# Both edge gathers of a two-layer graph network in groups of 128 edges, with the sorted records held on chip

## The edit

Groups are of 128 edges, taken four at a time (a quad); there are 1664 of them per layer, each with one indirect DMA of 128 rows. The sort turns a record's slot so that one partition's records of all groups are contiguous; all records are loaded once, into an on-chip tensor that both gathers use, and ScalarE copies the row numbers of a quad into a small ring for GpSimd. VectorE and TensorE read the tile numbers of a quad into registers. `gather_sum0` also turns the places with TensorE and stores them as `lo_rows`. In `gather_heads` SyncE loads the places of a quad's 512 edges to every partition (256 KB), VectorE compares them with the lane number, which gives a turned one-hot, and four matmuls of it with the tile's own scores (kept on chip) give the own scores in PSUM. ScalarE scales the gathered rows in place, and one matmul of the plain one-hot with both heads' rows sums a group. `combine` no longer turns and stores `source_score`. VectorE adds a sum to its tile for each 128 edges, in both gathers.

```diff
@@ -44,15 +44,21 @@
 assert NCHUNK * CHUNK == LANE and NCHUNK % 2 == 0
 
 
-GROUP = 256
-GB = GROUP // P
-RING = 8
-NGROUP = (EDGES + NT * (GROUP - 1)) // GROUP
-SLOTS = NGROUP * GROUP
+GROUP = P
+QUAD = 4
+RING = 4
+NGROUP = -(-((EDGES + NT * (GROUP - 1)) // GROUP) // (QUAD * RING)) * QUAD * RING
+NQUAD = NGROUP // QUAD
+SLOTS = (NGROUP + 1) * GROUP
 FILLS = 8
-FILL = -(-(SLOTS + P) // (FILLS * P))
+FILL = -(-SLOTS // (FILLS * P))
 REC = 3
-assert P * LANE - EDGES <= P
+HEAD = 64
+NCOL = NGROUP // P
+assert P * LANE - EDGES <= P and NCOL * P == NGROUP
 
 
 HD = D // 2
...
@@ -364,11 +370,16 @@
                     link(nc.vector.tensor_tensor(own[:, :, :], member[:, :, :], ranks[:, :, :], ALU.mult))
                     link(nc.vector.tensor_reduce(pos_f[:, :], own[:, :, :].rearrange("p b t -> p t b"), AX.X,
                                                  ALU.add))
+                    link(nc.vector.tensor_scalar(slot_i[:, 0, :], pos_f[:, :], -1.0, None, ALU.add))
+                    nc.vector.tensor_scalar(slot_i[:, 1, :], slot_i[:, 0, :], P - 1, None, ALU.bitwise_and)
+                    link(nc.vector.tensor_scalar(slot_i[:, 2, :], slot_i[:, 0, :], GROUP.bit_length() - 1, None,
+                                                 ALU.arith_shift_right))
                     wait_slot()
-                    nc.vector.tensor_scalar(pos_ring[:, s, :], pos_f[:, :], -1.0, None, ALU.add)
+                    nc.vector.scalar_tensor_tensor(pos_ring[:, s, :], slot_i[:, 1, :], float(NGROUP + 1),
+                                                   slot_i[:, 2, :], ALU.mult, ALU.add)
                     nc.vector.tensor_copy(rec_ring[:, s, :, :], rec[:, bass.ds(t0, CHUNK), :]).then_inc(ranked, 1)
 
-                RANK_LINKS = 7
+                RANK_LINKS = 9
 
                 dve.wait_ge(x_in, 32)
...
@@ -492,86 +503,138 @@
     with ExitStack() as ctx, stage(nc, sem) as (sem, pool_sem):
         sb = lambda n, s, d: ctx.enter_context(nc.sbuf_tensor(n, s, d))
-        X, iota, tid = c["X"], c["iota"], c["tid"]
-        rec = sb("b_rec", [P, RING, GB, REC], I32)
-        rec_f = rec[:, :, :, :].bitcast(F32)
-        rows = sb("b_rows", [P, RING, GB, D], F32)
-        spot = sb("b_spot", [P, RING, GB, P], F32)
...
+        X, iota, tid, rec, ident = c["X"], c["iota"], c["tid"], c["rec"], c["ident"]
+        rec_f = rec[:, :, :].bitcast(F32)
+        rows = sb("b_rows", [P, RING, QUAD, D], F32)
+        spot = sb("b_spot", [P, RING, QUAD, P], F32)
+        lo_rows = sb("b_lo_rows", [P, NCOL, P], F32)
+        picks = sb("b_picks", [P, RING, QUAD], I32)
...
-        LAG = 4
...
+        BANKS = 8
+        by_lane = dram["sorted_edges"][0:P * (NGROUP + 1), :].rearrange("(p g) c -> p g c", p=P)
+        turns = [range(j, min(j + QUAD, NCOL)) for j in range(0, NCOL, QUAD)]
         with nc.Block() as block:
             @block.sync
             def _(sp):
-                def load(i, k, first):
-                    if not first:
-                        sp.wait_ge(summed, i * RING + (k + 1 - RING))
-                    sp.dma_start(rec[:, k, :, :].rearrange("p e c -> p (e c)"),
-                                 dram["sorted_edges"][bass.ds((i * RING + k) * GROUP, GROUP), :].rearrange(
-                                     "(p e) c -> p (e c)", p=P)).then_inc(rec_in[k], 16)
-                each_group(sp, load)
+                sp.dma_start(rec[:, 0:HEAD, :], by_lane[:, 0:HEAD, :]).then_inc(head_in, 16)
+                sp.dma_start(rec[:, HEAD:NGROUP, :], by_lane[:, HEAD:NGROUP, :]).then_inc(rec_in, 16)
+                sp.wait_ge(lo_ready, len(turns))
+                sp.dma_start(dram["lo_rows"].rearrange("(j p) n -> p j n", p=P), lo_rows[:, :, :]).then_inc(lo_out, 16)
+                sp.wait_ge(lo_out, 16)
             @block.gpsimd
             def _(pool):
-                def gather(i, k, first):
-                    pool.wait_ge(rec_in[k], i * 16 + 16)
+                def gather(i, r, first):
+                    pool.wait_ge(picks_ready, i * RING + (r + 1))
+                    if not first:
+                        pool.wait_ge(summed, (i * RING + (r + 1 - RING)) * QUAD)
                     pool.sem_inc(turn, 1)
-                    for e in range(GB):
+                    for e in range(QUAD):
                         nc.gpsimd.indirect_dma_start(
-                            rows[:, k, e, :], None, dram["table0"][:, :],
-                            bass.IndirectOffsetOnAxis(rec[:, k, e, 2:3], 0)).then_inc(rows_in[k], 16)
-                each_group(pool, gather)
+                            rows[:, r, e, :], None, dram["table0"][:, :],
+                            bass.IndirectOffsetOnAxis(picks[:, r, e:e + 1], 0)).then_inc(rows_in[r], 16)
+                each_quad(pool, gather)
             @block.vector
             def _(dve):
-                def build(i, k):
-                    dve.wait_ge(rec_in[k], i * 16 + 16)
-                    for e in range(GB):
-                        last = nc.vector.tensor_scalar(spot[:, k, e, :], iota[:, :], rec_f[:, k, e, 0:1],
-                                                       rec_f[:, k, e, 1:2], ALU.is_equal, ALU.mult)
-                    last.then_inc(spot_ready, 1)
-                def add(i, k, very_first=False):
-                    dve.wait_ge(summed, i * RING + (k + 1))
-                    if not very_first:
-                        dve.wait_ge(added, i * RING + k)
-                    dve.sem_inc(turn, 1)
-                    t = dve.value_load(tid[0:1, bass.ds(i * RING + k, 1)], min_val=0, max_val=NT - 1)
-                    nc.vector.tensor_tensor(X[:, bass.ds(t, 1), :].rearrange("p a d -> p (a d)"),
-                                            X[:, bass.ds(t, 1), :].rearrange("p a d -> p (a d)"),
-                                            bank[k % RING][:, 0:D], ALU.add).then_inc(added, 1)
-                def step(i, k, first):
-                    build(i, k)
-                    if not first or k >= LAG:
-                        add(i, k - LAG, first and k == LAG)
-                each_group(dve, step)
-                for k in range(NGROUP % RING - LAG, NGROUP % RING):
-                    add(NGROUP // RING, k)
+                dve.wait_ge(head_in, 16)
+                def build(i, r):
+                    for e in range(QUAD):
+                        g = (i * RING + r) * QUAD + e
+                        nc.vector.tensor_scalar(spot[:, r, e, :], iota[:, :],
+                                                rec_f[:, bass.ds(g, 1), 0:1].rearrange("p a c -> p (a c)"),
+                                                rec_f[:, bass.ds(g, 1), 1:2].rearrange("p a c -> p (a c)"),
+                                                ALU.is_equal, ALU.mult).then_inc(spot_ready, 1)
+                def tiles(i, r):
+                    return [dve.value_load(tid[0:1, bass.ds((i * RING + r) * QUAD + e, 1)], min_val=0, max_val=NT - 1)
+                            for e in range(QUAD)]
+                def add(i, r, ts, very_first=False):
+                    for e in range(QUAD):
+                        g = (i * RING + r) * QUAD + e
+                        dve.wait_ge(summed, g + 1)
+                        if not (very_first and e == 0):
+                            dve.wait_ge(added, g)
+                        dve.sem_inc(turn, 1)
+                        at = X[:, bass.ds(ts[e], 1), :].rearrange("p a d -> p (a d)")
+                        nc.vector.tensor_tensor(at, at, bank[(r * QUAD + e) % BANKS][:, 0:D],
+                                                ALU.add).then_inc(added, 1)
+                def step(i, r, first):
+                    late = not first or r >= 1
+                    ts = tiles(i, r - 1) if late else None
+                    build(i, r)
+                    if late:
+                        add(i, r - 1, ts, first and r == 1)
+                for r in range(RING):
+                    step(0, r, True)
+                dve.wait_ge(rec_in, 16)
+                with dve.Fori(1, NQUAD // RING) as i:
+                    for r in range(RING):
+                        step(i, r, False)
+                add(NQUAD // RING - 1, RING - 1, tiles(NQUAD // RING - 1, RING - 1))
+            @block.scalar
+            def _(act):
+                def pick(i, r):
+                    nc.scalar.activation(picks[:, r, :], rec[:, bass.ds((i * RING + r) * QUAD, QUAD), 2],
+                                         ACT.Copy).then_inc(picks_ready, 1)
+                act.wait_ge(head_in, 16)
+                for r in range(RING):
+                    pick(0, r)
+                for b, js in enumerate(turns):
+                    act.wait_ge(lo_turned, b + 1)
+                    nc.scalar.activation(lo_rows[:, js[0]:js[-1] + 1, :].rearrange("p j n -> p (j n)"),
+                                         bank[b][:, 0:len(js) * P], ACT.Copy).then_inc(lo_ready, 1)
+                act.wait_ge(rec_in, 16)
+                with act.Fori(1, NQUAD // RING) as i:
```

(257 more changed lines are left out.)

115 lines of the change are left out of this document (10 added, 105 removed).

## What the kernel has to compute

```python
N, D, E = 6250, 256, 206250
# layer 0: weighted sum of projected neighbours
x_proj = layernorm(x) @ W.T
msgs = edge_weight[:, None] * x_proj[dst]          # one 256-wide row per edge
x = x + segment_sum(msgs, src, num_segments=N)
x = x + moe0(layernorm(x))
# layer 1: two attention heads of 128 each (xn = layernorm(x))
for head in 0, 1:
    h = xn @ Wh.T + bh
    score = (h @ ah[:128])[src] + (h @ ah[128:])[dst]
    e = exp(-where(score > 0, score, 0.2 * score))
    row_sum = segment_sum(e, src, N)
    num = segment_sum(e[:, None] * h[dst], src, N)
    out[head] = elu(num / row_sum[:, None])
x = x + concat(out)
x = x + moe1(layernorm(x))
```

## Baseline

| | |
|---|---|
| time, median of 3 executions | 8555.54 us (8553.36 to 8556.28) |
| span of the profiled execution | 9823.5 us |
| sort and first projection | slices 1 to 10 |
| `gather_sum0` | slices 10 to 20 |
| MoE 0 | slices 21 to 25 |
| `gather_heads` | slices 26 to 37 |
| MoE 1 | slices 38 to 40 |

### Profiler output for the unedited kernel

The page is one execution under the profiler, slowest core; times in us unless marked ns, Lnnn a source line. Parts: engine busy times, 40 slices in busy tenths (PEclk is TensorE's granted clock), DMA queues, the critical chain, the costliest instruction groups (busy, mean ns, idle before and its releaser), DMA issues. The chain is left out here.

```text
span 9823.5 us, 113549 instructions
## 1 busy us (share of the span) xinstructions
PE 4321.5 (44%) x16220; PEld 3308.4 (34%) x16221; DVE 4135.8 (42%) x16636; ACT 1920.3 (20%) x6348; POOL 5414.3 (55%) x5438
## 2 busy tenths in 40 slices
PE   0000000001444444444445975555555555542798
PEld 0000000000333333333334755554455444442564
DVE  6233233221333333333342356666666666654224
ACT  0000000000000000000012444444444444432233
POOL 4777777777666666666623045555555555542104
PEclk9999999999666666666667985555555555555895
DMA  3000000000333333333343235555554545563223
GB/s 112 5 5 5 4 5 5 3 1 23 86 87 88 88 88 88 87 88 86 86 81 116 75 101 119 116 117 116 115 118 118 115 112 117 118 86 132 89 64 116
DMA packets 764884, 781.04 MB, mean 80 GB/s; under 512 B 387311, under 2 KB 637469, under 8 KB 764830
## 3 DMA queue, kind: packets, MB, share of 16 engines
q0 software_dynamic: 234368, 505.44, 20.0%
q1 hardware_dynamic: 513406, 253.53, 11.4%
q10 hardware_dynamic: 17056, 21.50, 0.7%
HBM read 673.35 MB, written 106.56 MB: 79 GB/s over the span
## 5 line engine op out<-in xcount | busy, mean ns | idle before, releaser
L1569 POOL DMA_INDIRECT g_rows<-table,g_rec x1708 | 1633.5, 956 | 1335.5 <-DMA g_rec<-sorted_edges 767.1
L1675 PE MATMUL bank<-g_rows,g_scaled 128*128 128x129 f32 x6832 | 1658.0, 422 | 1329.0 <-ACT g_scaled L1660 771.6
L527 POOL DMA_INDIRECT b_rows<-table,b_rec x1708 | 1622.7, 950 | 985.3 <-issue 583.1
L295 POOL DMA_INDIRECT sorted_edges<-rec_ring,pos_ring x1612 | 1770.8, 1099 | 611.9 <-issue 490.6
L571 PE MATMUL bank<-b_rows,b_spot 128*128 128x256 f32 x3416 | 1242.6, 523 | 1945.4 <-DVE b_spot L538 685.6
L1675 PEld LDWEIGHTS bank<-g_rows,g_scaled 128*128 128x128 f32 x6832 | 1454.6, 315 | 1532.4 <-issue 1211.5
L571 PEld LDWEIGHTS bank<-b_rows,b_spot 128*128 128x128 f32 x3416 | 847.0, 264 | 2341.1 <-issue 1644.1
L1601 DVE SCALAR_TENSOR_TENSOR g_picked<-iota,g_rec,g_ss 128x128 f32<-128x128 f32 x3416 | 1025.4, 349 | 622.1 <-DMA g_ss<-source_score 332.6
L1660 ACT ACTIVATE g_scaled<-g_spot,g_e 128x128 f32<-128x128 f32 x3416 | 1090.9, 390 | 27.7
L550 DVE TENSOR_TENSOR X<-X,bank 128x256 f32 x854 | 359.9, 421 | 1676.5 <-issue 1187.5
L1271 POOL DMA_INDIRECT c_yr<-dram_made,c_pos_ring x196 | 192.3, 981 | 987.8 <-DVE c_pos_ring L1280 913.2
(11 more groups left out here) (225 smaller groups left out, 4684.8 us busy)
## 6 DMA issues: line engine op xcount, KB each, us to landing
g_ss<-source_score SPq DMA_DIRECT2D x854, 128.0 KB
e_xr<-dram_sent SPq DMA_DIRECT2D x218, 128.0 KB
dram_made<-e_xr SPq DMA_DIRECT2D x218, 128.0 KB
b_rows<-table,b_rec POOLq DMA_INDIRECT x1708
g_rows<-table,g_rec POOLq DMA_INDIRECT x1708
sorted_edges<-rec_ring,pos_ring POOLq DMA_INDIRECT x1612
dram_sent<-zeros SPq DMA_DIRECT2D x1, 14592.0 KB
b_rec<-sorted_edges SPq DMA_DIRECT2D x854, 3.0 KB
```

The lines of the kernel that those rows point to most:

```text
L295: nc.gpsimd.indirect_dma_start(sorted_edges[:, :], bass.IndirectOffsetOnAxis(pos_ring[:, s, t:t + 1], 0), rec_ring[:, s, t, :], None).then ...
L527: nc.gpsimd.indirect_dma_start(rows[:, k, e, :], None, dram["table0"][:, :], bass.IndirectOffsetOnAxis(rec[:, k, e, 2:3], 0)).then_inc(row ...
L1569: nc.gpsimd.indirect_dma_start(rows[:, k, e, :], None, dram["table1"][:, :], bass.IndirectOffsetOnAxis(rec[:, k, e, 2:3], 0)).then_inc(row ...
L1675: last = nc.tensor.matmul(bank[k][:, h * HW:(h + 1) * HW], scaled[:, k, e, h, :], rows[:, k, e, h * HW:(h + 1) * HW], start=(e == 0 and h ...
```

## Forecast, written ahead of the run

The prediction took GpSimd's indirect DMAs to bound the kernel where the change acts. From 8555 us it took 110 us for fewer gathers and 80 us for record-load stalls, giving 8365 us, range 8120 to 8600.

## Measured

The kernel now needs 10.9% more time.

The changed kernel takes 9488.7 us (9483.7 to 9491.7) against 8555.9 us: ratio 1.109, 95% interval 1.107 to 1.111, slower by 933 us. Forecast were 8365 us and a range of 8120 to 8600.

A forecast was written before the change was run, and what follows sets the result against it.

The forecast's parts named there:

- GpSimd sets the pace in the kernel before, at 1.25 us per gather of 128 rows: Both gathers: GpSimd's indirect DMAs bound the kernel; 1708 gathers at a 1.25 us pitch make 2135 us for each layer.
- The stalls on record loads belong mostly to the recorded execution: Stalls on record loads (767.1 us in the second gather) mostly belong to the recorded execution, 1268 us longer than the time.
- 44 gathers fewer per layer and the rest of the stalls are worth 110 + 80 = 190 us: GpSimd in both gathers: 88 x 1.25 = 110 us saved by fewer gathers, 80 us by record loads going.
- the second term: GpSimd's waits for record loads: 80 us saved, counted as what remains of that stall without recording.
- VectorE needs about 4.4 us per quad, with under 1 us for tile numbers and waits, and stays under GpSimd's 5.0 us: VectorE per quad: 1.4 us one-hots, 0.3 scores, 1.7 additions, under 1 tile numbers and waits; about 4.4 against GpSimd's 5.0.
- The strongest way to the other side, VectorE at 5.6 us per quad and 8865 us: Both layers: VectorE's four chained additions and four tile-number reads per quad add 499 us, giving 8865 us; slower had chance 0.17.
- The rest (TensorE, ScalarE, the sort) is off the path: Other work is off the path: ScalarE some 3.7 us per quad; the sort's three small VectorE instructions hidden behind 26 scatters.

## Review

### Why the prediction was wrong

The main cause of the slowdown: for each four groups of 128 edges (a quad) VectorE reads four tile numbers into registers in a row, each followed by two bounds instructions, and stands still for 2.7 to 2.8 us meanwhile on average. That puts its turn at 6.2 us per quad in the first gather and 6.5 us in the second, over the 5.0 and 5.2 us that GpSimd needs for four gathers. With these reads taken away (all sums to one tile) the changed kernel took 8423 us instead of 9489; with one read of four registers for the four, without bounds instructions and with nothing left out, it took 8440 us.

- *GpSimd sets the pace in the kernel before, at 1.25 us per gather of 128 rows*: right. With the second gather left out, the first ran at 400 gathers in 500 us.
- *The stalls on record loads belong mostly to the recorded execution*: right. In the run without the second gather GpSimd's idle time in the first was 544.5 us, and for 495.1 us of it GpSimd waited for nothing that the profile shows, which is the 0.30 us between gathers; the recorded execution of the whole kernel had 985.3 us there. For the second gather it is only inferred: leaving it and its closing step out saved 2280 us, against 2135 us for its gathers at 1.25 us.
- *44 gathers fewer per layer and the rest of the stalls are worth 110 + 80 = 190 us*: near, and the second term was too large. Without VectorE's reads the gain was 135 us (8558 to 8423).
- *VectorE needs about 4.4 us per quad, with under 1 us for tile numbers and waits, and stays under GpSimd's 5.0 us*: this term failed. The instructions were sized well, but ahead of the one-hots VectorE stood still for 2.7 us on average, and the semaphores between the four additions took 3 x 0.23 = 0.69 us; that is 3.4 us in a quad of 6.5 us in the second gather. In the kernel before, one read served 256 edges, and VectorE had time to spare (742 of 1500 us of waiting for TensorE's sums, in the first gather), which left room for that read; an addition that followed at once in the timeline made reads look free. Without the reads the same VectorE work kept up with GpSimd.
- *The strongest way to the other side, VectorE at 5.6 us per quad and 8865 us*: the right mechanism, too small and with too little weight (0.17 for slower). The quads took 6.19 and 6.54 us, against 5.01 and 5.17 us with VectorE's reads taken away. That is 416 x (1.18 + 1.37) = 1061 us on top of 8423, together 9484 us; 9489 were measured.
- *The rest (TensorE, ScalarE, the sort) is off the path*: right. TensorE waited for VectorE's one-hots for 1125 us in the first gather and 568 us in the second, ScalarE for its scores for 1443 us. Without TensorE's reads the time stayed at 9488 us, and the sort's scatters kept their 1.10 us.

The Trainium skill, page "DMA: Bandwidth & Descriptors", section "Latency and other measured facts", gives `tensor_load` a floor of about 600 ns. The trace doesn't bear that out for these reads, which it records under that name: each took 0.30 us, and 0.43 us passed from one to the next in a row without bounds instructions; the measurement decides. With its bounds instructions it was 0.71 us, so that the stated figure would have come near the whole price, but by chance.

The remedy follows from the cause: one read of four registers without bounds instructions (the sort already keeps the tile numbers in range) left a gap of 0.35 us, and the kernel took 8440 us, 1.5% under the kernel before and 11% under the changed one.

### What to carry to other kernels

Count register reads on a compute engine as work in its order: they don't show as busy, so VectorE at 46% busy was the bottleneck. The sign was a gap of nearly the same length once in every turn, in which the engine waited for nothing that the profile shows ("issue"), while the other engines waited for it. When a change makes groups smaller, multiply what is paid once per group (reads, bounds, semaphores), and try one read for several numbers, and bounds proved elsewhere, before the arrangement is given up. A read can pass unseen where the engine would wait anyway: that its cost doesn't show in one kernel doesn't make it free in the next.

### What the runs showed of the hardware

- Bounds instructions of a register read are not free: 0.14 us each on average. Without them the kernel took 8582.3 us instead of 9488.7, which is 906 of the 1065 us that reads and bounds cost together (9488.7 against 8423.4 us with neither).
- A read of four registers in one instruction costs little more than a read of one: 0.34 against 0.30 us in the trace.
- A longer loop body can cost more than a deeper ring gives. With eight quads in VectorE's loop instead of four one gap in eight was 5.8 to 6.2 instead of 2.67 us; with four, one gap in four was 3.09. The queue that brings instructions moved 288 packets instead of 35. After the branch back VectorE's next instruction came 3.09 us later on average, and a packet of that queue lay in that time at 50 of 51 returns. With four quads it was 0.23 us, and no packet. The Trainium skill, page "Runtime: NRT & Kernel Launch", section "Instruction fetch mechanics", says that a taken branch whose target is outside the window of instructions held makes the engine wait for a fetch; these runs agree with it.
- The pace of the gathers alone doesn't set TensorE's granted clock. It was 0.61 of full speed in the changed kernel (a mean between its levels of 1.2 and 2.4 GHz) and 0.50, the lower level, with three more reads per group in the kernel before. At 400 gathers in 500 us it was 0.62 in the first gather of the kernel before and, with 399 gathers and about as many matmuls, 0.77 in that of the changed kernel without VectorE's reads. What makes the difference was not tested. TensorE was off the path in the changed kernel, since it waited for VectorE.
